# Sparse search attention: another order of the matmuls in a slot, and another order of the users of a small PSUM bank

### What does this kernel compute?

```python
Q = heads(x @ Wq + bq)
K = heads(x @ Wk + bk)
V = heads(x @ Wv + bv)
scores = jnp.einsum('bhqd,bhkd->bhqk', Q, K) / np.sqrt(d)
k_keep = int(s * (1.0 - SPARSITY))
vals, idx = jax.lax.top_k(scores, k_keep)
...
sparse = jnp.zeros((n, s), scores.dtype).at[rows, idx.reshape(n, k_keep)].set(vals.reshape(n, k_keep)).reshape(b, H, s, s)
attn = jax.nn.softmax(sparse, axis=-1)
out = jnp.einsum('bhqk,bhkd->bhqd', attn, V)
```

### What was edited?

On TensorE, the matmul of a key tile's scores into `h_p` is taken out of the pair that follows the threshold scores `g_p` of the next key tile and is put in front of them; it now starts the accumulation in `h_p`, and the masked matmul ends it. The wait on ScalarE's exponential (`s_exp`), which guards `h_p`, moves with it. Of the users of `db`, the statistics T move from slot 15 to slot 13, the dropped sums F1 from 13 to 14 and the finished sums F0 from 14 to 15, on TensorE and on VectorE.

```diff
-        order = ["flag", "F1", "F0", "T"]
+        order = ["flag", "T", "F1", "F0"]
...
-                return 4 + 4 * (N - 2) + 2 * (g - N - 2) + n - 1
+                return 4 + 4 * (N - 2) + 2 * (g - N - 2) + n - 2
...
+                        back, k = late(s)
+                        if keys(g, back):
+                            q = (r - back) % 2
+                            ch, i = k // QUAD, k % QUAD
+                            at = slice(ch * P, (ch + 1) * P)
+                            wait(pe, s_exp, TILES * (g - back) + k - 1)
+                            pe.matmul(h_p[:, k % 2, :], stack_k[rows_of(i, STAT), q, SIDE_EXP, i // 2, at],
+                                      stack_q[rows_of(i, STAT), q, i // 2, :], start=True, stop=False)
                         back, k = unit(s)
                         if keys(g, back):
...
-                            wait(pe, s_exp, TILES * (g - back) + k - 1)
                             wait(pe, s_mk, TILES * (g - back) + k + 1)
-                            pe.matmul(h_p[:, k % 2, :], neg_i[:, :], drop[:, ch % 2, i, :], start=True, stop=False)
-                            pe.matmul(h_p[:, k % 2, :], stack_k[rows_of(i, STAT), q, SIDE_EXP, i // 2, at],
-                                      stack_q[rows_of(i, STAT), q, i // 2, :], start=False, stop=True).then_inc(s_hp, 1)
+                            pe.matmul(h_p[:, k % 2, :], neg_i[:, :], drop[:, ch % 2, i, :], start=False, stop=True).then_inc(s_hp, 1)
...
-                        if s in (13, 14) and ends(g):
-                            k = 14 - s
...
-                        if s == 15 and finals(g):
+                        if s == 13 and finals(g):
                             o = to(pe, g, "T").bitcast(BF16)
...
+                        if s in (14, 15) and ends(g):
+                            k = 15 - s
...
                     masks(g, 13)
-                    if ends(g):
-                        dropped(g, r)
-                    masks(g, 14)
-                    if ends(g):
-                        finish(g, r, batch)
-                    masks(g, 15)
                     if finals(g):
                         o = used(dve, g, "T").bitcast(BF16)
                         wait(dve, s_st[q], 64 * alike(r, batch, 2))
                         dve.tensor_copy(statT[:, q, :], o[0:QUAD * STAT, 0:S]).then_inc(s_df, 1)
+                    masks(g, 14)
+                    if ends(g):
+                        dropped(g, r)
+                    masks(g, 15)
+                    if ends(g):
+                        finish(g, r, batch)
```

More of the change, by code:

```diff
@@ L1386, in emit @@
                                                   stat_part[:, t, :, :, :].rearrange("p i k j -> p (i k j)"), m.ident_b[:, :])
+                            mm.then_inc(s_du, 1)
+                        if s in (14, 15) and ends(g):
+                            k = 15 - s
+                            o = to(pe, g, f"F{k}")
+                            wait(pe, s_u, 2 * (g - 3))
+                            for t in range(TB):
+                                mm = pe.transpose(o[:, t * P:(t + 1) * P], u_sb[:, k, t * P:(t + 1) * P], m.ident[:, :])
                             mm.then_inc(s_du, 1)
```

### Where does the old version spend its time?

One profiled execution on the slowest core, in us unless ns is written; L12 is line 12 of the kernel. 1 busy time (PEld: TensorE's weight loads), 2 busy tenths in 40 slices (PEclk: granted clock), 3 DMA queues, 4 the chain that ended last, 5 costly groups with the idle time before them and its releaser, 6 DMA issues. The chain is left out here.

```text
span 3359.8 us, 65843 instructions
## 1 busy us (share of the span) xinstructions
PE 2679.4 (80%) x16015; PEld 1057.0 (31%) x16015; DVE 2283.5 (68%) x4828; ACT 2144.0 (64%) x4878; POOL 1172.7 (35%) x2719
## 2 busy tenths in 40 slices
PE   6989888998636768878878878787787875888888
PEld 4555556775401111111111111111111241222234
DVE  3666653334646878778787787787877547888745
ACT  3555533333388868888878888887885244777710
POOL 0000000000057656676766766676766000000000
PEclk8999999999855655566555655665655777999988
DMA  3000000001711000100100100100000033111000
GB/s 92 2 2 2 2 2 1 1 0 52 254 24 28 23 23 20 29 27 21 28 21 25 29 22 25 28 23 26 21 25 21 4 131 93 40 40 39 26 1 25
DMA packets 130630, 109.33 MB, mean 33 GB/s; under 512 B 14793, under 2 KB 129641, under 8 KB 130225
## 3 DMA queue, kind: packets, MB, share of 16 engines
q1 hardware_dynamic: 130224, 105.30, 10.6%
HBM read 61.60 MB, written 42.47 MB: 31 GB/s over the span
## 5 line engine op out<-in xcount | busy, mean ns | idle before, releaser
L1403 ACT ACTIVATE se_junk<-se_score,se_nt 128x512 bf16<-128x512 f32 x1024 | 725.0, 711 | 79.8 <-POOL se_nt L1164 62.2
L1148 POOL TENSOR_TENSOR se_work<-se_side,se_score 128x512 f32<-128x512 bf16 x512 | 587.8, 1164 | 186.9 <-DVE se_ext L1461 175.4
L1416 ACT ACTIVATE se_w<-se_h_p 128x512 f32<-128x512 f32 x512 | 300.0, 586 | 261.8 <-PE se_h_p L1360 247.9
L1541 DVE TENSOR_SCALAR se_drop<-se_g_p 128x512 bf16<-128x512 f32 x512 | 351.6, 687 | 154.8 <-PE se_g_p L1344 137.0
L1454 DVE TENSOR_SCALAR_CACHE_REDUCE se_score<-se_cb 128x512 f32<-128x512 f32 x512 | 346.9, 680 | 142.2 <-PE se_cb L1322 121.8
L1344 PE MATMUL se_g_p<-se_stack_q,se_stack_k 54*128 54x512 bf16 x512 | 286.9, 560 | 174.1 <-DVE se_drop L1541 167.3
L1407 ACT ACTIVATE se_side<-se_score,se_level 128x512 bf16<-128x512 f32 x512 | 362.3, 712 | 3.5 <-POOL se_level L1170 2.9
L1864 DVE TENSOR_REDUCE dn_stat<-dn_s_p 128x2 f32<-128x1024 f32 x256 | 306.3, 1220 | 58.6 <-PE dn_s_p L1803 54.6
L1461 DVE MAX8 se_ext<-se_work 128x8 f32<-128x512 f32 x512 | 344.5, 684 | 0.0
L1845 ACT ACTIVATE dn_e<-dn_h_p 128x512 f32<-128x512 f32 x512 | 277.0, 595 | 81.4 <-PE dn_h_p L1788 79.4
L1322 PE MATMUL se_cb<-se_score_k,se_score_q 48*128 48x512 bf16 x512 | 272.0, 570 | 45.8 <-DVE se_score L1454 35.4
(11 more groups left out here) (347 smaller groups left out, 4645.1 us busy)
## 6 DMA issues: line engine op xcount, KB each, us to landing
se_stack_k<-parts SPq DMA_DIRECT2D x128, 96.0 KB, 2.8
parts<-ps_part SPq DMA_DIRECT2D x24, 384.0 KB, 3.1
parts<-ps_part SPq DMA_DIRECT2D x24, 256.0 KB, 2.3
se_score_q<-parts SPq DMA_DIRECT2D x64, 96.0 KB, 2.4
se_score_k<-parts SPq DMA_DIRECT2D x64, 96.0 KB, 2.5
se_stack_q<-parts SPq DMA_DIRECT2D x64, 96.0 KB, 2.5
parts<-pd_part SPq DMA_DIRECT2D x16, 384.0 KB, 3.2
dn_stack_q<-parts SPq DMA_DIRECT2D x64, 96.0 KB, 2.3
```

Of the source, the lines that this page charges most:

```text
L1148: pool.tensor_tensor(work[:, j % 8, :], side[:, j, :], score[:, (r - back) % 2, j, :], ALU.mult).then_inc(s_wk, 1)
L1403: act.activation(junk[:, n % 2, :], score[:, p, col, :], ACT.Sign, bias=nt[:, p, col:col + 1], accum_out=cs[:, p, rnd, col:col + 1]).then_ ...
L1416: act.activation(w[:, ch % 2, i, :], h_p[:, k % 2, :], ACT.Exp).then_inc(s_exp, 1)
L1541: dve.tensor_scalar(drop[:, ch % 2, i, :], g_p[:, :], 0.0, None, ALU.is_lt).then_inc(s_mk, 1)
```

### How long did it take before?

| what | value |
|---|---|
| time before, median of 3 runs | 3343.64 us (3342.51 to 3351.78) |
| the profiled execution: its time, its span | 3361.59 us, 3359.8 us |
| granted TensorE clock, mean over the span | 0.745 |
| PE busy | 2679.4 us (80%) |
| VectorE (DVE) busy | 2283.5 us (68%) |
| ScalarE (ACT) busy | 2144.0 us (64%) |
| GpSimd (POOL) busy | 1172.7 us (35%) |

### What did the forecast say?

No engine alone sets the search stage's pace; time is lost where one idles for another. Three waits a group, 3 x 0.56 = 1.7 us at most, give some 45 us over 32 groups: 3298 us, range 3245 to 3350.

### Did it help?

The edit saved 1.5% of the run time.

The changed kernel takes 3296.35 us (median of 4 runs, 3290.15 to 3310.04), beside 3346.55 us for the kernel before: a ratio of 0.9847, 95% interval 0.9828 to 0.9865, which is 50 us less. The two profiled executions lie further apart than these medians: 3361.59 us before and 3290.15 us after, 71 us, so differences between their traces are read against 71 us.

A forecast was written before the change was run, and what follows sets the result against it.

The forecast's parts named there:

- no engine sets the pace alone: Search stage: of 800 us, ScalarE is busy 676, TensorE 646, VectorE 636; time is lost where one idles for another.
- one matmul of about 0.56 us: TensorE, before the threshold scores: a longer wait for VectorE's mask shrinks by this matmul, and h_p finishes that much earlier.
- shorter waits for `h_p`: ScalarE, search stage: nearly all of 1.7 us a group reaches it, limited by its 5.2 us of h_p idle.
- the 2.59 us wait of the bank's transposes for the score copy: TensorE, small bank: this wait stays, since the scores of that slot are already in front of the transposes.
- TensorE's own wait for the mask shrinks by a matmul: TensorE before the threshold scores: each longer wait shrinks by 0.56 us, 1.7 of 4.8 us a group at most.
- three waits a group: TensorE's long waits for the drop mask: about three pieces a group, 3 x 0.56 = 1.7 us at most.
- 45 us in all: Whole kernel: gain over 32 groups if nearly all of 1.7 us a group reaches ScalarE.
- The bank order was counted as zero: Small bank: statistics come two slots earlier, but no row shows a wait for them, so zero gain.
- The danger: TensorE's exponential wait before threshold scores: 0.44 us in five slots a group, 16 us over 32 groups, 3360 us; slower 0.17.

### Why was the prediction right?

**The main cause.** The time fell because, in a slot that begins with TensorE waiting for VectorE's drop mask, the key tile's score matmul no longer stands between that mask and ScalarE's exponential. With this move alone the kernel took 3290.14 us beside 3363.3 before (ratio 0.9788). With the new bank order held the same, the matmul behind the threshold scores cost 72 us (3376.81 against 3304.71 without it); in front of them it cost nothing that could be measured (0.9847 of before with it, 0.9837 without, measured apart).

**The steps that held.** The prediction said that no engine sets the pace alone, that the change brings one matmul of about 0.56 us from behind each long wait for the mask to the front of it, and that this reaches ScalarE as shorter waits for `h_p`, the PSUM tile that the exponential reads. ScalarE's wait for h_p fell from 247.9 to 150.7 us over the trace. In the two single slots read, h_p was ready 1.69 us behind the end of TensorE's wait before, and 1.15 us after. It also said that the 2.59 us wait of the bank's transposes for the score copy stays: that wait still totals 38.3 us in 800 us of the search stage, before 39.7. That TensorE's own wait for the mask shrinks by a matmul did not show in its total, which grew from 75.4 to 104.6 us in the same 800.

**The number of waits was too low.** The sum took three waits a group, 3 x 0.56 = 1.7 us, and 45 us in all. The trace of before has 61 waits of TensorE for the mask in the same 800 us (us in total, times, longest):

```profile
PE se_g_p L1344 <- DVE se_drop L1541: 75.4, 61, 3.3
```

The stretch holds 15.6 groups of 16 key tiles, so that is 3.9 waits a group; 50 of them last 0.56 us or longer, and a shorter one can give only its own length. Added up so, they come to 31.3 us in 800, which is 2.0 us a group and an estimated 64 us over 32 groups. The matmul's move alone measured 73 us. The view of waits of the kernel before has the count; the sum took three from the timeline of one group.

**The bank order was counted as zero, and costs.** The prediction saw no wait for the statistics and gave the bank order no price. Alone it made the kernel 0.5% slower (1.0049, 1.0025 to 1.0073), 13.5 us by the medians. What was overlooked is who waits for the users that moved later: ScalarE's exponential of the floors (the factors of the dropped sums) waits for the finished sums, 67.9 us in 30 waits with the bank order alone. With that wait freed the ratio was 1.0024 (1.0008 to 1.004), so part of the cost may lie there and the other 0.24% lies elsewhere in the bank order; where, stays open. The two misses had opposite signs, so it is partly luck that the 45 us predicted lie so near the 50 measured: the estimate of 64 us less 13.5 is 50 too. The 50 itself is not firm. The kernel before took 3346.55 us beside the changed kernel and 3363.3 and 3365.93 us at other times, against which the changed kernel's 3296.35 us would be 67 to 70 us less.

**The danger did not come.** The strongest way to the other side was that the wait for the exponential, which now stands in front of the threshold scores, would hold TensorE 0.44 us in a third of the slots. The moved matmul idles 6.7 us for it in the whole trace of the changed kernel (last number of its row):

```profile
L1341 PE MATMUL se_h_p<-se_stack_q,se_stack_k 54*128 54x512 bf16 x512 | 260.3, 508 | 8.9 <-ACT se_w L1421 6.7
```

The weight load still names the exponential as its releaser 86 times, as it did 123 times before, but TensorE is then still at earlier matmuls: that row told of the order of events, not of lost time.

**The clock is not the main cause.** The granted clock in the search stage rose from 0.59 to 0.66 and the threshold scores' matmul fell from 560 to 521 ns. But two kernels with all the matmuls and nearly the same clock there, 0.62 with the matmul's move alone and 0.61 with the bank order alone, took 3290.14 and 3376.81 us; of these 87 us the bank order costs some 13.5. The latter is slower than before, though its clock was higher than the 0.59 of before. With the score matmul left out the clock was 0.62, the threshold matmul 557 ns, and the ratio to before the same (0.9837); with it issued twice the clock was 0.66 again and the kernel slower than without it (3325.59 against 3304.71 us). How much the higher clock gave back by itself was not measured.

**Why not more.** Between the two profiled executions, 71 us apart, ScalarE's wait for h_p lost 97 us; 27 us came back as waits for GpSimd's thresholds and 9 us at the floors. TensorE's own wait for the mask grew from 167.3 to 213.3 us over the trace: it has become less of a limit.

### What carries over to other kernels?

In an engine that works in order, look at what stands behind a long wait and does not need it: each such instruction moved ahead of the wait is worth, once per wait, at most its own duration, or the length of the wait where that is shorter. So count the waits, and do not add up their lengths or the instructions. Where users of a shared buffer are reordered, list for every user that moves later who waits for its last result, on every engine; here another engine's small exponential came to wait 67.9 us, though freeing it gave back only about half of that order's cost (ratio 1.0049 to 1.0024). Before calling a rise of the clock the cause, look for two runs with the same work and nearly the same clock and compare their times.

### What did the runs show of the hardware that was not expected?

In most of these windows TensorE ran at half clock while it was fully busy, and at the higher rate near idle time. Windows of the kernel before (start and end, length, busy time of PE, PEld, DVE, ACT, POOL, then the granted clock):

```profile
1797.00:1800.00 3.00, 3.00 (x14) 1.21 (x12) 2.12 (x5) 3.00 (x9) 1.62 (x10) 0.50 0.01 3
1800.00:1803.00 3.00, 3.00 (x8) 0.54 (x6) 2.46 (x6) 3.00 (x9) 2.81 (x7) 0.50 0.00 0
1803.00:1806.00 3.00, 3.00 (x15) 0.41 (x14) 2.97 (x9) 2.98 (x9) 2.55 (x5) 0.50 0.00 0
1806.00:1809.00 3.00, 2.12 (x9) 0.47 (x5) 2.73 (x9) 1.23 (x3) 2.38 (x7) 0.75 0.06 17
1809.00:1812.00 3.00, 1.29 (x5) 0.68 (x5) 2.53 (x4) 3.00 (x10) 2.70 (x5) 0.82 0.43 117
1812.00:1815.00 3.00, 3.00 (x9) 1.12 (x8) 2.04 (x7) 2.17 (x6) 1.76 (x9) 0.50 0.00 0
...
1836.00:1839.00 3.00, 2.10 (x5) 0.40 (x4) 3.00 (x8) 3.00 (x10) 2.32 (x2) 0.50 0.00 0
...
1845.00:1848.00 3.00, 2.98 (x20) 1.15 (x16) 2.35 (x5) 2.94 (x8) 2.02 (x8) 0.99 0.01 3
```

A clock of 0.50 is 1.2 GHz, and 0.75 and 0.82 are windows with part of their time at 2.4 GHz; a 512-column matmul is listed with 0.61 us at the one and 0.39 at the other. The last two lines show that it also goes the other way: a window with 0.90 us idle at 0.50, and a nearly full one at 0.99. Where the steps can be seen, the engine had been busy without a break before the clock rose (from 1797 to 1806 at 0.50, ahead of the first matmul of 0.39 us at 1807.74), and had idled before it fell (2.59 us up to 1810.71, ahead of the matmul of 0.61 us at 1811.62). The Trainium skill, page "TensorE: Matmul & The Clock Gate", section "Part 1: The HAM clock gate", names the same two levels and gives the lower one to an engine that has been idle and the higher one to one that has been busy. This trace agrees with the levels, and with the direction of both steps. It shows besides that nine microseconds of unbroken work ran at 0.50 ahead of the rise. What decides it here was not tried.
